# One core, 32 images: short products spread over four 64x64 tiles of TensorE, middle rows in 14 rounds, and copies moved between the engines

**Trace summary.** How to read it: one execution, slowest core, us unless ns; L and a number is a source line. 1 busy time by engine, 2 the same in 40 slices (tenths; PEclk the granted TensorE clock), 3 DMA queues, 4 the chain that set the end, 5 groups by cost and what they waited for, 6 DMA issues and landing times.

```text
span 574.3 us, 15060 instructions
## 1 busy us (share of the span) xinstructions
PE 540.4 (94%) x6224; PEld 273.3 (48%) x6224; DVE 410.3 (71%) x668; ACT 458.4 (80%) x480; POOL 404.8 (70%) x261
## 2 busy tenths in 40 slices
PE   1597899999999999999999999999999999999994
PEld 1244444455555454555544455545454555554552
DVE  5676667777777777777877777777778777877444
ACT  4678888888888888988988889888888988987331
POOL 3334557777877777788777777877777788777773
PEclk9979989999999999999999999999999999999999
DMA  8924557887777778877777887777688877444457
GB/s 341 418 106 175 189 205 295 331 336 281 272 283 278 275 319 336 310 278 275 282 275 291 331 337 286 270 284 280 255 332 336 318 272 281 159 171 175 170 196 309
DMA packets 45843, 156.70 MB, mean 273 GB/s; under 512 B 4176, under 2 KB 12880, under 8 KB 45776
## 3 DMA queue, kind: packets, MB, share of 16 engines
q1 hardware_dynamic: 45776, 155.74, 71.2%
HBM read 75.97 MB, written 75.50 MB: 264 GB/s over the span
## 4 chain that ended last, share of the span: by engine, by line
PE 91%; ACT 2%; DVE 2%; DMA 1%; issue 1%; POOL 1%; DVEq 0%; SPq 0%; ACTq 0%
PE ps L823 33%; PE ps L884 24%; PE ps L874 23%; PE ps L850 9%; PE ps L961 2%; ACT unused L455 2%; DMA X<-x 1%; DVE X L609 1%; POOL dyn_a L390 0%; PE ps L951 0%; ACT f_hi L489 0%; POOL dyn_a L392 0%; POOL dyn_a L387 0%; DVEq L120 0%; POOL dyn_b L388 0%
## 5 line engine op out<-in xcount | busy, mean ns | idle before, releaser
L609 DVE SCALAR_TENSOR_TENSOR X<-ps,out_bias,X 128x960 f32<-128x960 f32 (+1 forms) x131 | 119.2, 922 | 46.0 <-PE ps L884 46.0
L884 PE MATMUL ps<-Y,const 64*128 64x480 f32 (+1 forms) x768 | 148.7, 508 | 1.3 <-DVE Y L679 0.8
L455 ACT ACTIVATE unused<-X,neg_mean 128x2304 bf16<-128x2304 f32 x64 | 141.2, 2208 | 2.3 <-DVE neg_mean L717 2.3
L366 POOL TENSOR_TENSOR X<-X,lone 128x960 f32<-128x960 f32 x61 | 134.5, 2224 | 7.4 <-ACT lone L433 7.4
L467 ACT ACTIVATE unused<-X 128x2304 bf16<-128x2304 f32 x64 | 135.7, 2121 | 4.8 <-DMA X<-x 4.8
L874 PE MATMUL ps<-X,wcn_t 128*64 128x384 f32 (+1 forms) x768 | 135.9, 504 | 2.1 <-DVE wcn_t L708 1.7
L387 POOL TENSOR_TENSOR dyn_a<-const,pool_g 128x576 f32<-128x576 f32 x32 | 36.9, 1152 | 138.8 <-DVE pool_g L632 138.8
L650 DVE TENSOR_REDUCE feats<-X 128x6 f32<-128x1536 f32 x64 | 109.4, 1746 | 6.7 <-DMA X<-x 6.7
L884 PEld LDWEIGHTS ps<-Y,const 64*128 64x128 f32 x768 | 64.2, 186 | 62.2 <-issue 45.9
L433 ACT ACTIVATE lone<-ps,out_bias 128x960 f32<-128x960 f32 x61 | 64.5, 1057 | 33.9 <-PE ps L884 33.9
L874 PEld LDWEIGHTS ps<-X,wcn_t 128*64 128x64 f32 x768 | 53.3, 140 | 76.0 <-issue 60.9
(11 more groups left out here) (69 smaller groups left out, 478.3 us busy)
## 6 DMA issues: line engine op xcount, KB each, us to landing
X<-x SPq DMA_DIRECT2D x64, 1152.0 KB, 8.3
out<-X SPq DMA_DIRECT2D x62, 1152.0 KB, 6.3
stack<-f_hi SPq DMA_DIRECT2D x64, 32.5 KB, 1.9
stack<-f_lo SPq DMA_DIRECT2D x64, 32.5 KB, 5.8
out<-X SPq DMA_DIRECT2D x4, 480.0 KB, 3.2
const<-consts SPq DMA_DIRECT2D x1, 460.0 KB, 8.7
out<-X SPq DMA_DIRECT2D x2, 192.0 KB, 4.7
```

Source lines behind the costliest of these rows:

```text
L366: nc.gpsimd.tensor_tensor(out, out, unit_lone(t), ALU.add).then_inc(added, 1)
L455: nc.scalar.activation(unused[:, t], pixels(u, t), ACT.Square, scale=1.0 / SIDE, bias=neg_mean[:, n % 2, 1:2], accum_out=feats[:, (n + 1) ...
L609: nc.vector.scalar_tensor_tensor(out=out, in0=unit_psum(piece, bank), scalar=out_bias[:, t:t + 1], in1=out, op0=ALU.add, op1=ALU.add).then ...
L884: mm = nc.tensor.matmul(ps[:, bank + q, col:col + width], wft[lanes, t, :], Y[lanes, n % 2, at:at + width], start=True, stop=True)
```

**Starting point.**

| what | value |
|---|---|
| time, median of 3 runs | 572.85 us (572.68 to 574.9) |
| profiled execution: its own time, its span | 576.09 us, 574.3 us |
| PE (TensorE matmuls) busy | 540.4 us, 94%, 6224 instructions |
| PEld (TensorE weight loads) busy | 273.3 us, 48% |
| ACT (ScalarE), DVE (VectorE), POOL (GpSimd) busy | 458.4 us (80%), 410.3 us (71%), 404.8 us (70%) |
| granted TensorE clock, mean | 0.989 of full speed |
| HBM traffic | 264 GB/s over the span |

**Reference program.**

```python
f = relu(einsum('oc,nchw->nohw', Wc, xn) + bc)             # 256 -> 64 channels
gk1 = relu(mean(xn, (2, 3)) @ Wc.T + bc)
g_kern = (gk1[:, :, None] * Wkk + bkk).reshape(N, 64, 3, 3)
xm = xn.reshape(N, C, 3, 16, 3, 16).max((3, 5))
sk = relu(einsum('oc,nckl->nokl', Wc, xm) + bc)
dynW = relu(einsum('oj,ncjkl->nockl', Wck, stack([g_kern, sk], 2)) + bck)   # 64x64 3x3 filter per image
y = conv3x3(f[n], dynW[n], padding 1) + b_ad               # 64 -> 64 channels
out = x + einsum('oc,nchw->nohw', Wf, y) + bf              # 64 -> 256 channels
```

**Change tried.** The output products, the middle rows and the matmuls of the group statistics are cut to 64x64 tiles, so that of the steady work only the projection of f uses another shape. The middle rows' low-times-high and high-times-low products are divided over both row tiles in 14 rounds of up to four matmuls, which leave two partial sums in two banks; VectorE adds them with one reduction. A small DMA more for each image brings rows of f's high part to the upper partitions. ScalarE copies y's main part out of PSUM and writes the features, both VectorE's before. VectorE takes over one output unit of 960 columns, so one unit instead of two goes by ScalarE and GpSimd; GpSimd makes one ReLU of ScalarE's. Bank assignment and the order of the steps on all engines are new; the middle rows stand ahead of units 2 to 5.

```diff
-OUT_UNITS = ((0, 0, 6), (0, 1, 2), (0, 2, 6), (1, 2, SHARED), (1, 0, 2), (1, 1, 6))
-AIDED = (0, 4)
-DIRECT = (1, 2, 3, 5)
-LAST_UNITS = ((0, 2, 2), (1, 2, SHARED), (0, 0, 2), (0, 1, 6), (1, 0, 0), (1, 1, SHARED))
+OUT_UNITS = ((0, 0, 6), (0, 1, 2), (0, 2, 2), (1, 0, SHARED), (1, 2, 6), (1, 1, 2))
+AIDED = (3,)
+ORDER = (1, 0, 2, 3, 4, 5)
+DIRECT = tuple(k for k in ORDER if k not in AIDED)
...
         ps = ctx.enter_context(nc.psum_tensor("ps", [P, 8, BANK], F32))
...
+                    if part == 0:
+                        sp.dma_start(upper[CM:P, n % 2], f[0:CM, n % 2, HROWS + 1 - some:HROWS + 1, :]) \
+                            .then_inc(stacked[u], 16)
...
+                    pool.wait_ge(wcn_ready, count(min(n + 3, N - 1), 1))
                     add_to_x(n, k, *OUT_UNITS[k])
...
             def weights_low(n):
                 u, lap = n % RING, n // RING
                 if inside(n):
+                    pool.wait_ge(dyn_step, count(n, DYN_STEPS, DYN_STEPS))
+                    nc.gpsimd.tensor_scalar(dyn_b[:], dyn_a[:], 0.0, None, ALU.max).then_inc(dyn_relu, 1)
+                    pool.wait_ge(dyn_hi_ready, count(n, 1))
                     pool.wait_ge(dyn_relu, count(n, 1))
                     wait(pool, rest_mm, n, -1)
...
             for i in range(1, N):
+                add_x(3, i - 2)
                 weight_sums(i + 1)
+                weights_low(i + 1)
                 f_low(i + 1)
-                weights_low(i + 1)
-                add_x(0, i - 1)
-                add_x(4, i - 1)
+            add_x(3, N - 2)
...
+            def y_main_out(n):
+                u, lap = n % RING, n // RING
+                if inside(n) and n < N - 1:
+                    act.wait_ge(main_mm, count(n, 1))
+                    nc.scalar.activation(Y[:, n % 2, 0:2 * MAIN].rearrange("p (b f) -> p b f", b=2),
+                                         ps[:, 0:2, 0:MAIN], ACT.Identity).then_inc(y_main, 1)
...
+            def features(n):
+                u, lap = n % RING, n // RING
+                if inside(n):
+                    act.wait_ge(neg_ready, count(n, 1))
+                    act.wait_ge(maxima, count(n, 2 * HALVES, 2 * HALVES))
+                    at = half(u, 0)
+                    room = X[:, at:at + HALVES * 2 * HPAD].rearrange("p (t s f) -> p t s f", t=HALVES, s=2)
+                    nc.scalar.activation(
+                        room[:, :, :, HPIX:HPIX + FEATS],
+                        feats[:, n % 2, :, 0:FEATS].unsqueeze(2).to_broadcast([P, HALVES, 2, FEATS]),
+                        ACT.Identity, bias=neg_mean[:, n % 2, 0:1]).then_inc(feats_read, 1)
...
-                    nc.scalar.activation(dyn_b[:], dyn_a[:], ACT.Relu).then_inc(dyn_relu, 1)
...
             for i in range(EARLY, N):
-                unit(0, i - 1)
                 deviation(i + 1)
+                features(i + 1)
                 square_sum(0, i + 2)
                 square_sum(1, i + 2)
+                channel_mean(0, i + 3)
                 f_out(i + 1)
-                channel_mean(0, i + 3)
+                y_main_out(i)
                 weights_high(i + 1)
-                unit(4, i - 1)
+                unit(3, i - 1)
                 channel_mean(1, i + 3)
             y_main_last()
             unit_last()
...
-                    nc.vector.tensor_copy(Y[:, n % 2, 2 * MAIN:HPIX], ps[:, rest_bank(n), 0:REST]) \
-                        .then_inc(y_rest, 1)
+                    both = ps[:, REST_BANK:REST_BANK + 2, 0:REST].rearrange("p q f -> p f q")
+                    nc.vector.tensor_reduce(Y[:, n % 2, 2 * MAIN:HPIX], both, AX.X, ALU.add).then_inc(y_rest, 1)
...
+                gains(i + 1)
                 unit(0, i - 1)
-                unit(1, i - 1)
-                gains(i + 1)
                 outer_maxima(0, i + 2)
                 if i < EARLY:
                     negate_mean(i + 2)
                 outer_maxima(1, i + 2)
+                y_rest_out(i)
                 unit(2, i - 1)
                 unit(3, i - 1)
-                y_main_out(i)
                 unit(4, i - 1)
                 unit(5, i - 1)
-                y_rest_out(i)
             unit(1, N - 2)
+            unit(0, N - 2)
             y_rest_out(N - 1)
             unit(2, N - 2)
...
             def conv_rest(n):
                 u, lap = n % RING, n // RING
                 if not inside(n):
                     return
                 pe.wait_ge(dyn_lo_ready, count(n, 1))
                 if n > 0:
-                    pe.wait_ge(f_evac, count(min(n + 1, N - 1), 2, 2))
-                if 0 < n < N - 1:
-                    wait_left(pe, n - 1, 3)
-                if n == N - 1:
-                    pe.wait_ge(y_rest, n)
-                pe.wait_ge(stacked[u], (lap + 1) * 64)
-                for w, lanes in ((dyn_hi, slice(0, P)), (dyn_lo, slice(0, CM))):
-                    for tap in range(TAPS):
-                        dy, dx = divmod(tap, K)
-                        for h in range(2):
-                            r = REST_ROWS * h + dy
-                            mm = nc.tensor.matmul(
-                                ps[CM * h:CM * (h + 1), rest_bank(n), 0:REST],
-                                w[lanes, n % 2, tap, :],
-                                stack[lanes, n % 2, r:r + REST_ROWS, LEFT - 1 + dx:LEFT - 1 + dx + SIDE],
-                                start=(w is dyn_hi and tap == 0), stop=(w is dyn_lo and tap == TAPS - 1))
+                    wait_left(pe, n - 1, 0)
+                pe.wait_ge(stacked[u], (lap + 1) * 80)
+                def middle(tap, h):
+                    return stack, REST_ROWS * h + tap // K
+                def above(tap, h):
+                    return (f_hi if h else upper), tap // K
+                first, last = range(TAPS // 2 + 1), range(TAPS // 2, TAPS)
+                high = [(dyn_hi, middle, (tap, tap)) for tap in range(TAPS)]
+                tiles = (
+                    high + [(dyn_lo, middle, (TAPS - 1 - tap, tap)) for tap in first[:-1]],
+                    [(dyn_lo, above, taps) for taps in zip(first, last)] + high,
+                )
+                for k in range(max(len(products) for products in tiles)):
+                    for q, h in ((0, 0), (1, 1), (0, 1), (1, 0)):
+                        if k >= len(tiles[q]):
+                            continue
+                        w, where, taps = tiles[q][k]
+                        lanes = slice(CM * q, CM * (q + 1))
+                        f, r = where(taps[h], h)
+                        dx = taps[h] % K
+                        mm = nc.tensor.matmul(
+                            ps[CM * h:CM * (h + 1), REST_BANK + q, 0:REST],
+                            w[lanes, n % 2, taps[h], :],
+                            f[lanes, n % 2, r:r + REST_ROWS, LEFT - 1 + dx:LEFT - 1 + dx + SIDE],
+                            start=(k == 0), stop=(k == len(tiles[q]) - 1))
                 mm.then_inc(rest_mm, 1)
...
             def product(n, k, t, piece, bank):
                 at, width, _ = PIECES[piece]
                 col = unit_at(bank)
-                for q in range(2):
-                    lanes = slice(CM * q, CM * (q + 1))
-                    mm = nc.tensor.matmul(ps[:, bank + q, col:col + width], wft[lanes, t, :],
+                for q, h in ((0, 0), (1, 1), (0, 1), (1, 0)):
+                    lanes, rows = (slice(CM * tile, CM * (tile + 1)) for tile in (q, h))
+                    mm = nc.tensor.matmul(ps[rows, bank + q, col:col + width], wft[lanes, t, rows],
                                           Y[lanes, n % 2, at:at + width],
                                           start=True, stop=True)
...
                         pe.wait_ge(y_rest, 1)
                     else:
-                        wait_left(pe, n - 1, 5)
+                        wait_left(pe, n - 1, 4)
                 if k == 1:
                     pe.wait_ge(f_evac, count(n + 1, 2, 2))
                     if n > 0:
-                        wait_left(pe, n - 1, 4)
+                        wait_left(pe, n - 1, 5)
                 if k == 2:
-                    pe.wait_ge(y_rest, count(n, 1))
-                    wait_left(pe, n, 0)
-                if k == 3:
                     pe.wait_ge(f_evac, f_left)
                     if n == N - 2:
-                        pe.wait_ge(y_rest, N)
+                        wait_left(pe, n, 1)
+                if k == 3:
+                    pe.wait_ge(f_evac, f_left)
+                    if n == N - 2:
+                        wait_left(pe, n - 1, 3)
                     pe.wait_ge(var_ready, count(min(n + 2, N - 1), 1))
                     pe.wait_ge(neg_ready, count(min(n + 3, N - 1), 1))
                     pe.wait_ge(gains_ready, count(min(n + 2, N - 1), 1))
                 if k == 4:
-                    pe.wait_ge(f_evac, f_left)
-                    wait_left(pe, n, 1)
+                    pe.wait_ge(y_rest, count(n + 1, 1))
                 if k == 5:
```

(100 more changed lines are left out.)

1 line of the change is left out of this document (removed).

**Estimate beforehand.** TensorE was taken to bound the kernel; output units 0.4 us, group sums 0.1 and middle rows 0.1 make 0.6 us an image, 30 times: 18 us off 572.85 us, so 555 us predicted, range 541 to 573 us.

**Outcome.** The kernel now needs 7.3% less time.

The changed kernel takes 532.06 us (median of 4 runs, 531.41 to 533.12) against 573.74 us for the kernel before in the same comparison: a ratio of 0.9275, 95% interval 0.9246 to 0.9304. That is 41.7 us less, where 18 were forecast.

A forecast was written before the change was run, and what follows sets the result against it.

The forecast's parts named there:

- TensorE as the bound, and an 18 us gain from it: Whole kernel: TensorE's matmuls are 91% of the chain that ended last; 0.6 us less an image, 30 times, gives 18 us.
- With one shape and f's evacuation no longer waited for, 0.4 us of this should go.: Six output units: of 0.7 us an image for tile-shape changes, waits and loads above 3.84 us of columns, 0.4 us goes.
- 0.22 us for a round of four 480-column matmuls: Convolution: cost of one four-tile round, from 36 matmuls in 305.51 to 307.51; used to price a float32 unit at 0.8 us.
- Middle rows 0.1 us less: Middle rows: 1.64 us now, 14 rounds of 192 columns are 1.12 us, but issue and loads may bind; 0.1 us counted.
- The 43 ns for a matmul: Middle rows in the kernel before: 14 short matmuls take 0.6 us or more, about 43 ns each, read as possible issue rate.
- the way to 582 us: Middle rows: 56 short matmuls bound by issue take 2.4 us, 0.8 more, with 0.5 back elsewhere; slower by over 0.5%: chance 0.11.
- Group sums 0.1 us less: Matmuls of the group statistics, 0.32 us an image: the change should give 0.1 us.
- f's evacuation (ScalarE's copy of f out of PSUM) no longer waited for: Output units: TensorE no longer waits for this copy; counted with the single tile shape in the 0.4 us an image.
- ScalarE about even, start and end as they are: ScalarE, 80% busy, gives up one unit and one ReLU, takes one same-size copy and the small features; start and end unchanged.

**Why the forecast had the direction and missed the size.**

**The main cause.** TensorE sets the pace, and each change between tile shapes (128x64, 64x128, 128x128, 64x64) costs it about 0.14 to 0.16 us. In the traces the next weight load isn't taken ahead of its matmul at such a change (in the kernel before the load and the matmul of output products 2 to 5 both start at 313.56, after 0.39 us without a load), while within one shape a stage's loads began 0.21 us ahead. That this missing overlap is the whole of the price was not tested by itself; the price was. The kernel before has eight changes in each image and the changed one two. With the output products alone put back on 64x128 tiles (six changes more) the kernel took 560.73 us instead of 532.06, 0.95 us more an image; with two changes added and not one matmul more it took 541.3 us, 0.27 us more an image. With all old shapes in the new order it took 581.85 us, above the 573.5 of the kernel before. Counted from the kernel before, an image takes 1.57 us less, and 1.40 of it is an estimate from these runs: six changes at 0.135 us (0.81), four rounds of short matmuls fewer in the middle rows (0.32), and a wait for f's copy out of PSUM that is gone (0.27).

**Share of each part in the 1.57 us an image.** Products' shape 0.95 us; middle rows 0.59 us (putting their 18 rounds back gave 548.98 us), of which four rounds of 0.08 us are 0.32 and two changes 0.27; group sums' shape 0.09 us (16.61 - 15.93 - 0.59, the images of the runs with all old shapes and with the products' alone); the new order and the moved copies by themselves -0.06 us (16.55 - 16.61). These shares hold for putting the parts back in this order: a shape is worth more or less as its neighbours have it.

**TensorE as the bound, and an 18 us gain from it.** The bound was right and so was the direction. The forecast gave 0.6 us an image, and 1.57 were measured, so that 532.06 us lies below its lower end of 541. What failed are two terms of its sum, the output products with 0.4 us and the middle rows with 0.1 us, each by about 0.5 us.

**"With one shape and f's evacuation no longer waited for, 0.4 us of this should go."** This step failed: the products' shape alone was worth 0.95 us an image. It took the 0.7 us that the six output products ("units") cost above their columns as a lump, and let only part of it go. The units with the small matmuls of the group statistics took 2.13 + 2.73 = 4.86 us before and take 1.73 + 2.28 = 4.01 after, 0.85 us less. Moreover the cost of a change falls also on the stage ahead of it. The convolution's first nine taps (term 0) went from 2.00 to 1.88 us when the products after them got their shape, and its last nine (term 2) went from 1.99 to 1.90. No term of the sum had that, since no price was put on one change, and the changes were not counted. The forecast's 0.22 us for a round of four 480-column matmuls held a change too: it was read from nine rounds ahead of one, 2.00 us, and ahead of a stage of their own shape nine take 1.88 us, 0.21 a round.

**Middle rows 0.1 us less.** This term was mis-sized as well: 0.59 us. The forecast had worked out 1.12 us of columns against 1.64 and gave most of the difference away, for fear that 56 short matmuls (there are 54) would be bound by issue or loads. They were not. A round of four on four tiles starts every 0.08 us (292.06, 292.15), which is 192 columns at the full granted clock of 2.4 GHz, so 14 rounds took 1.11 us, as their columns say. The 43 ns for a matmul that the forecast read from the kernel before was half a round of two tiles and no rate of issue. For the same reason the way to 582 us did not come about. The other part of the 0.59 us, two changes of shape, was in no term.

**Group sums 0.1 us less.** The size was right: putting their old shape back on top of the others' cost 0.09 us. There it added no change, as both neighbours had another shape either way; between 64x64 products it would add two, which no run shows.

**f's evacuation (ScalarE's copy of f out of PSUM) no longer waited for.** Right: with the same matmuls, units 2 to 5 took 2.46 us in the new order and 2.73 in the old. But this 0.27 us was used up by two more changes of shape when the old shapes were kept. Order and shapes belong together: the products' new shape alone in the old order gave only 0.24 us an image (568.28 us), with TensorE idle for 0.19 us until f's evacuation ended.

**ScalarE about even, start and end as they are.** Nearly right: ScalarE's busy time went from 458.4 to 441.1 us, 80% to 83% of the span, and start and end together cost 0.7 us. How close it is shows when the group sums moved back by one unit, with the products on 64x128 tiles: f's evacuation began 1.25 us after the projection instead of 0.44, TensorE stood idle for 0.35 us an image, and the 0.30 us that two changes fewer gave were lost (560.88 us against 560.73).

What stays open: six changes at 0.135 us are 0.81 us, and the products' 64x128 shape cost 0.95. A block of such products takes 0.21 us more than its columns with 4 matmul records in it, 0.21 with 8 and 0.22 with 16, so the other 0.14 us comes with the block and not with every load in it. It may be the block's first load (0.19 us for a 64x128 float32 one, 0.11 for a 64x64 float16 one, means of the kernel before) or the leaving of the block; neither was tried.

**What to carry to other kernels.**

In a kernel bound by TensorE, write the tile shape beside every stage of the steady round, count the changes, and price one from the trace: look for a stage's excess over its columns that is the same for a short and a long block, with a weight load behind it that starts only together with its matmul. Giving neighbours the same shape paid here even where it doubled the number of matmuls (0.95 us an image), while giving it to the same stages between others of another shape paid little (0.24 us). Then look at which wait ends the stages that moved closer together, since 0.3 us saved on TensorE here once turned wholly into waiting for ScalarE.

**What the hardware showed that was not expected.**

Four 64x64 tiles with matmuls of only 192 columns keep the full column rate, weight loads included: a round of four every 0.08 us, at a granted clock of 1.00 in that stretch. Two added changes between 64x64 tiles (float16) and 128x64 tiles (float32), with no other work, cost 0.27 us. The timeline counts TensorE as busy across such a change (1.98 us of 1.98 in term 0 of the kernel before), so a busy share of 94% hid about 1.1 us in each image (an estimate, eight changes at 0.135 us); it shows in the idle time of the weight loads and in the distance from start to start.
